# A fourth PSUM bank for the energies, a second context buffer, and a new order of small work in an attention and expert kernel

### Which function is being tuned?

```python
# attention, per batch b
q = ctx @ Wq.T + bq; k = ctx @ Wk.T + bk        # 512 x 128 each
p = softmax(q @ k.T)                            # 512 x 512
x = x + einsum('bln,bmn->blm', layernorm(x), p)
# feed-forward on layernorm(x): 8 routed experts (top 2 by sigmoid score + bias) and a shared one
scores = sigmoid(xt @ gate.T); sel = top_k(scores + expert_bias, 2)
routed = xt[token] * score                      # scaled rows, in bfloat16 for the experts
out = shared_expert(xt); out[token] += expert_e(routed)
x = x + out
```

### Which lines change?

The fourth energy tile goes to bank 7 (`EB`). To keep that bank's other uses apart, the gate waits for exps, the energies of the last batch wait for the first gate's read, and the ranks and positions of batch 0 move to later places in TensorE's and VectorE's order. The contexts alternate between two buffers, so that loads stand earlier in the queue, and the first context is loaded and used in halves. The addition of eps to the variances becomes a tensor_tensor with a constant tile. Experts 4 and 5 are loaded after the rows of batch 1 are sent.

```diff
+            ctxb_sb = stage_w.enter_context(nc.sbuf_tensor("ctxb_sb", [P, CC, L], F32))
+        EB = [S[2], S[0], S[1], GB]
...
# queue of loads
             def load_ctx(b):
-                if b >= 1:
-                    sp.wait_ge(proj_done, 2 * b)
-                sp.dma_start(ctx_sb[:, :, :], ctx_rows[b]).then_inc(ctx_in, 16)
+                if b == 0:
+                    for c in range(CC):
+                        sp.dma_start(ctx_sb[:, c, :], ctx_rows[b][:, c, :]).then_inc(ctx0_in[c], 16)
+                    return
+                if b >= 2:
+                    sp.wait_ge(proj_done, 2 * (b - 1))
+                sp.dma_start(ctx_of[b % 2][:, :, :], ctx_rows[b]).then_inc(ctx_in[b % 2], 16)
...
             load_ctx(0)
             sp.wait_ge(bqk_in, 32)
+            load_ctx(1)
             load_x(0)
             load_xt(0)
...
-            load_ctx(1)
+            load_ctx(2)
             load_x(1)
+            load_xt(1)
             load_x(2)
-            load_ctx(2)
-            load_xt(1)
+            load_ctx(3)
             load_x(3)
-            load_ctx(3)
             load_xt(2)
...
# GpSimd
+            nc.gpsimd.memset(eps[:, :], EPS).then_inc(const_made, 1)
...
             x_lo(2, T - 1, T)
+            pool.wait_ge(proj_done, 2 * B)
             load_experts(3, 4)
...
-            pool.wait_ge(swlo_ready, NC)
-            load_experts(4, 6)
             scale_rows(1)
             send_rows(1)
             rstds(3, var2, var2_ready, rstd2, rstd2_ready)
+            pool.wait_ge(swlo_ready, NC)
+            load_experts(4, 6)
...
# ScalarE
-                    nc.scalar.activation(p_sb[:, t, :], S[(2 + t) % 3][:, :], ACT.Exp,
+                    nc.scalar.activation(p_sb[:, t, :], EB[t][:, :], ACT.Exp,
...
# VectorE
-                nc.vector.tensor_scalar(var1[:, g], stat1[:, g, 1], EPS, None, ALU.add).then_inc(var1_ready, 1)
+                nc.vector.tensor_tensor(var1[:, g], stat1[:, g, 1], eps[:, :], ALU.add).then_inc(var1_ready, 1)
...
-                    nc.vector.reduce_max(negmax[:, g:g + 1], S[(2 + t) % 3][:, :], AX_X, negate=True).then_inc(max_ready, 1)
+                    nc.vector.reduce_max(negmax[:, g:g + 1], EB[t][:, :], AX_X, negate=True).then_inc(max_ready, 1)
...
-                nc.vector.tensor_scalar(var2[:, g], stat2[:, g, 1], EPS, None, ALU.add).then_inc(var2_ready, 1)
+                nc.vector.tensor_tensor(var2[:, g], stat2[:, g, 1], eps[:, :], ALU.add).then_inc(var2_ready, 1)
...
+            maxes(0)
             ln1_stats(0, 0, 2)
-            maxes(0)
+            sums(0)
             ln1_stats(0, 2, T)
-            sums(0)
             ln1_end(0)
...
-                if j == 2:
-                    positions(0)
                 maxes(j + 1)
...
                 if j >= 1:
-                    x_out(j - 1, 0, T)
+                    x_out(j - 1, 0, 2)
+                if j == 2:
+                    positions(0)
+                if j >= 1:
+                    x_out(j - 1, 2, T)
...
# TensorE
-                    if t == 3:
-                        pe.wait_ge(exp_done, g - 2)
-                    nc.tensor.matmul(S[(2 + t) % 3][:, :], qk_sb[:, 0, t * P:(t + 1) * P], qk_sb[:, 1, :],
+                    if t == 3 and b == B - 1:
+                        pe.wait_ge(expz_ready, 1)
+                    nc.tensor.matmul(EB[t][:, :], qk_sb[:, 0, t * P:(t + 1) * P], qk_sb[:, 1, :],
...
             def gate(b):
+                if b + 2 < B:
+                    pe.wait_ge(exp_done, T * (b + 3))
...
-            project(0, 0, 2)
+            for c in range(CC):
+                pe.wait_ge(ctx0_in[c], 16)
+                for i in range(2):
+                    if c == 0:
+                        pe.wait_ge(wqk_in[i], 16)
+                    mm = nc.tensor.matmul(S[i][:, :], wqk_sb[:, i, c, :], ctx_sb[:, c, :],
+                                          start=(c == 0), stop=(c == CC - 1))
...
-                if j == 2:
-                    ranks(0)
                 p_transpose(j, 2, T)
                 energies(j + 1)
                 attend(j, 0)
                 if j >= 1:
                     x_transpose(j - 1, 0, 2)
+                if j == 2:
+                    pe.wait_ge(exp_done, G)
+                    ranks(0)
```

More of the change, by code:

```diff
@@ L71, in build @@
         with ExitStack() as stage_w:
-            w_front = stage_w.enter_context(nc.sbuf_tensor("w_front", [P, E // 2, NC, HID], F32))
+            w_front = stage_w.enter_context(nc.sbuf_tensor("w_front", [P, 3, NC, HID], F32))
+            ctxb_sb = stage_w.enter_context(nc.sbuf_tensor("ctxb_sb", [P, CC, L], F32))
             sw13_sb = stage_w.enter_context(nc.sbuf_tensor("sw13_sb", [P, NC, 2 * HID], F32))
@@ L101, in build @@
         mhalf = sb("mhalf", [P, T])
+        eps = sb("eps", [P, T])
         rstd1 = sb("rstd1", [P, G])
@@ L182, in build @@
         xet_sb = xs3_sb[:, :, :, :].rearrange("p k t n -> p (k t n)")[:, 0:RING * N].rearrange("p (q c t) -> p q c t", c=NC, t=P)
+        ctx_of = [ctx_sb, ctxb_sb]
         row_of = [xnb_sb, xn_sb, xnb_sb, xn_sb]
@@ L209, in build @@
         xs_out = sem("xs_out")
-        ctx_in = sem("ctx_in")
+        ctx_in = [sem(f"ctx_in{i}") for i in range(2)]
+        ctx0_in = [sem(f"ctx0_in{c}") for c in range(CC)]
         xt_in = sem("xt_in")
@@ L364, in _ @@
             nc.gpsimd.memset(xs_sb[:, :, :, N:ROW], 0.0).then_inc(const_made, 1)
-            pool.wait_ge(const_made, 11)
+            pool.wait_ge(const_made, 12)
             nc.gpsimd.affine_select(out=ident_f[:, :], in_=ident_f[:, :], compare_op=ALU.not_equal, fill=1.0,
@@ L547, in scale_rows @@
                 if b == 0:
-                    act.wait_ge(const_made, 11)
+                    act.wait_ge(const_made, 12)
                 for t in range(lo, hi):
@@ L721, in ln1_end @@
                 g = slice(b * T, (b + 1) * T)
-                nc.vector.tensor_scalar(var1[:, g], stat1[:, g, 1], EPS, None, ALU.add).then_inc(var1_ready, 1)
+                if b == 0:
+                    dve.wait_ge(const_made, 12)
+                nc.vector.tensor_tensor(var1[:, g], stat1[:, g, 1], eps[:, :], ALU.add).then_inc(var1_ready, 1)
             def maxes(b):
@@ L772, in top2 @@
                     dve.wait_ge(small_in, 32)
-                    dve.wait_ge(const_made, 11)
+                    dve.wait_ge(const_made, 12)
                 ins = nc.vector.tensor_scalar(expz[:, :, :], GB[:, 0:T * E].rearrange("p (t e) -> p t e", e=E), 1.0,
@@ L1001, in project @@
             def project(b, lo, hi):
-                pe.wait_ge(ctx_in, 16 * (b + 1))
+                pe.wait_ge(ctx_in[b % 2], 16 * ((b + 1) // 2))
                 for i in range(lo, hi):
-                    if b == 0:
-                        pe.wait_ge(wqk_in[i], 16)
                     if b >= 1:
@@ L1009, in project @@
                     for c in range(CC):
-                        mm = nc.tensor.matmul(S[i][:, :], wqk_sb[:, i, c, :], ctx_sb[:, c, :],
+                        mm = nc.tensor.matmul(S[i][:, :], wqk_sb[:, i, c, :], ctx_of[b % 2][:, c, :],
                                               start=(c == 0), stop=(c == CC - 1))
@@ L1071, in ranks @@
                 if b == 0:
-                    pe.wait_ge(const_made, 11)
+                    pe.wait_ge(const_made, 12)
                 n = T + 1 if b == B - 1 else T
@@ L1112, in _ @@
             keep_warm(8, GB)
-            project(0, 0, 2)
+            for c in range(CC):
[5 more added lines that the diff above has]
+                                          start=(c == 0), stop=(c == CC - 1))
+                    if c == CC - 1:
+                        mm.then_inc(proj_done, 1)
             pe.wait_ge(ident_made, 3)
```

### What does the profiler show before the change?

One profiled execution on the slowest core, in us unless ns is written; L12 is line 12 of the kernel. 1 busy time (PEld: TensorE's weight loads), 2 busy tenths in 40 slices (PEclk: granted clock), 3 DMA queues, 4 the chain that ended last, 5 costly groups with the idle time before them and its releaser, 6 DMA issues.

```text
span 259.7 us, 4047 instructions
## 1 busy us (share of the span) xinstructions
PE 240.0 (92%) x1143; PEld 152.5 (59%) x1143; DVE 172.9 (67%) x445; ACT 112.0 (43%) x215; POOL 135.1 (52%) x167
## 2 busy tenths in 40 slices
PE   7889999699968999789999999998999999998994
PEld 2324775366636778666758786654445445685772
DVE  0175795888875889996727962357676776424993
ACT  2276726464237887531577221344644454210000
POOL 3019970683425898976479750016776776730000
PEclk9999999999997999999999999999999999999999
DMA  3893791199006702692026992878998993019994
GB/s 121 323 371 116 260 186 56 45 301 234 17 0 191 178 3 87 103 216 98 0 107 134 185 334 62 105 160 165 161 204 168 186 191 102 31 53 311 363 394 174
DMA packets 52084, 42.19 MB, mean 162 GB/s; under 512 B 30302, under 2 KB 42079, under 8 KB 52064
## 3 DMA queue, kind: packets, MB, share of 16 engines
q1 hardware_dynamic: 35808, 26.70, 35.7%
q0 software_dynamic: 9808, 14.95, 26.2%
q10 hardware_dynamic: 6448, 0.29, 2.4%
HBM read 29.14 MB, written 14.88 MB: 169 GB/s over the span
## 4 chain that ended last, share of the span: by engine, by line
PE 43%; DVE 20%; POOL 13%; issue 11%; ACT 5%; DMA 5%; SPq 1%; ACTq 1%; POOLq 1%; DVEq 0%
POOL pairs_y L493 10%; PE bank L1010 6%; PE bank L1034 3%; PE bank L1022 3%; PE bank L1224 3%; POOL rows_x L427 3%; PE bank L1098 3%; PE bank L1100 3%; PE bank L1099 3%; PE bank L1166 3%; PE bank L1168 3%; PE bank L1167 3%; DVE ptl_sb L743 2%; DMA w_sb<-pairs_y 2%; DVE x_sb L828 2%
## 5 line engine op out<-in xcount | busy, mean ns | idle before, releaser
L493 POOL DMA_INDIRECT pairs_y<-ye_sb,dest_i x39 | 39.3, 1007 | 36.9 <-DVE dest_i L946 26.4
L1224 PE MATMUL bank<-w_sb,xs_sb 128*128 x156 | 40.0, 379 | 0.5 <-DMA xs_sb<-rows_x 0.5
L427 POOL DMA_INDIRECT rows_x<-xs_sb,slot_i x32 | 32.3, 1009 | 12.5 <-issue 8.1
L1098 PE MATMUL bank<-ptl_sb,xth_sb 128*128 128x512 f32 (+1 forms) x72 | 29.4, 408 | 1.4 <-DVE x_sb L828 1.4
L951 DVE TENSOR_TENSOR he_sb<-ge_sb,bank 128x256 bf16<-128x256 f32 x39 | 16.4, 420 | 18.7 <-ACT ge_sb L661 18.4
L661 ACT ACTIVATE ge_sb<-bank 128x256 f32<-128x256 f32 x39 | 14.9, 383 | 29.6 <-PE bank L1224 22.0
L1100 PE MATMUL bank<-pth_sb,xtl_sb 128*128 128x512 f32 (+1 forms) x72 | 26.7, 371 | 0.0
L1099 PE MATMUL bank<-pth_sb,xth_sb 128*128 128x512 f32 (+1 forms) x72 | 26.6, 370 | 0.0
L1240 PE MATMUL bank<-w_sb,het_sb 128*128 x78 | 23.3, 380 | 1.3 <-DVE het_sb L956 1.2
L437 POOL TENSOR_TENSOR xtl_sb<-xt_sb,xth_sb 128x512 fp32r<-128x512 f32 x16 | 21.1, 1337 | 5.3 <-ACT xth_sb L572 5.3
L1022 PE MATMUL bank<-qk_sb 128*128 128x512 f32 x32 | 16.7, 646 | 6.7 <-ACT p_sb L514 5.8
(11 more groups left out here) (193 smaller groups left out, 545.0 us busy)
## 6 DMA issues: line engine op xcount, KB each, us to landing
x_sb<-x_dram SPq DMA_DIRECT2D x4, 1024.0 KB, 7.9
xt_sb<-x_t_dram SPq DMA_DIRECT2D x4, 1024.0 KB, 5.4
w_sb<-w_t_dram POOLq DMA_DIRECT2D x8, 512.0 KB, 9.1
w_sb<-pairs_y SPq DMA_DIRECT2D x16, 256.0 KB, 6.0
out_dram<-x_sb SPq DMA_DIRECT2D x16, 256.0 KB, 5.3
ctx_sb<-ctx_t_dram SPq DMA_DIRECT2D x4, 512.0 KB, 3.6
w_sb<-w_t_dram POOLq DMA_DIRECT2D x8, 256.0 KB, 9.9
rows_x<-wqk_sb SPq DMA_DIRECT2D x8, 136.0 KB, 5.1
```

Of the source, the lines that this page charges most:

```text
L427: pool.indirect_dma_start(out=rows_x, out_offset=bass.IndirectOffsetOnAxis(ap=slot_i[:, k, b * T + t:b * T + t + 1], axis=0), in_=rows_sb[ ...
L493: pool.indirect_dma_start(out=pairs_y, out_offset=bass.IndirectOffsetOnAxis(ap=dest_i[:, i:i + 1], axis=0), in_=ye_sb[:, i % YRING, :], in ...
L1098: nc.tensor.matmul(O[t % 2][:, m], xth_sb[:, c, cols], ptl_sb[:, c, m], start=(c == 0), stop=False)
L1224: mm = nc.tensor.matmul(HE[r][:, :], xet_sb[:, i % RING, c, :], w13_sb[:, bass.ds(experts[i], 1), c, :], start=(c == 0), stop=(c == NC - 1))
```

### How fast was the old version?

| what | value |
|---|---|
| time before, median of 3 runs | 262.01 us (261.64 to 262.58) |
| the profiled execution's own time | 261.46 us |
| its span | 259.7 us |
| TensorE matmul busy | 240.0 us, 92% |
| VectorE busy | 172.9 us, 67% |
| ScalarE busy | 112.0 us, 43% |
| GpSimd busy | 135.1 us, 52% |
| mean granted TensorE clock | 0.993 |

### What happened to the run time?

The kernel now needs 0.74% less time.

| kernel | median us | runs | ratio to before [95%] |
|---|---|---|---|
| before, beside it | 262.47 (261.64 to 266.10) | 10 | 1 |
| changed | 259.94 (259.29 to 261.28) | 10 | 0.9926 [0.9900, 0.9952] |

The change makes the kernel faster by 0.74%, about 1.9 us. The ratio and its interval compare fast executions alone, not the two medians, which lie 2.5 us apart. The profiled execution took 260.60 us (before: 261.46), its span is 258.9 us (259.7), and the mean granted clock is 0.991.

What follows compares the result with a forecast made beforehand. The prediction took TensorE to set the time where the change acts. Its terms, 5.8 + 0.9 + 0.4 + 1 - 3, sum to about 5 us saved, giving 257.0 us, range 254.3 to 260.2.

Steps and rivals of the forecast that it cites:

- Waits for exps gone, 5.8 us: Attention: TensorE's three waits of a batch's fourth energy tile for the first tile's exp go with a fourth bank, 5.8 us.
- Late positions give back 3 us: GpSimd, end of attention: batch 0's positions come later, four row sets precede batch 3's normalisation; 3 us taken back.
- The forecast's way to a slower kernel: Late positions hold normalisation by 8 us or more, TensorE stands and loses its clock again: 263 us; chance of slower 0.06.
- Full clock behind the longest wait, 0.9 us: Batch 3's fourth energy tile: 2.08 us after the longest wait, batch 2's 1.14; without the wait some 0.9 us goes.
- The addition of eps as tensor_tensor, 1 us: VectorE, batch 2: the 2.16 us addition on 128x4 elements should be short as tensor_tensor; 1 us counted.
- Start, 0.4 us: Start: VectorE takes the maxima before the statistics and the fourth tile waits for nothing; estimated 0.4 us.
- The expert stage behind it only starts earlier.: Behind the attention: the expert stage was claimed only to start earlier, with no term of its own in the sum.
- The moved expert loads cost nothing.: GpSimd: the expert loads that move were claimed to fit where it waits anyway, with no term in the sum.

### Why the time fell, and by less than forecast

**The main cause.** The kernel is faster because the fourth energy tile no longer waits for the first one's exp. With that tile put back into the first one's bank, and the rest of the change kept, the kernel took 264.2 us, 1% more than before: the bank is worth 4.5 us within the change. It is little faster because the rest of the change costs 2.6 us. One part of the loss is the order of GpSimd's queue: with the normalisation of batch 3 moved ahead of the sends that wait for the late positions the kernel took 256.6 us, 2.9 us less by the ratios. Another is at the end, where the rows of the last expert took 3.64 us to land in place of 2.10, for a cause that stays open. The forecast had the direction and both mechanisms, the bank and the late positions; its change of 5 us was two and a half times the measured 1.9.

**Waits for exps gone, 5.8 us.** Right as a mechanism. In the changed kernel TensorE waits for no exp before an energy tile, and with the old bank 4.8 us of such waits return.

**Late positions give back 3 us.** Right as a mechanism: GpSimd was expected to normalise batch 3 late because it must first send rows whose positions now come late. It idled 4.41 us for the positions, sent four row sets, and began at 85.28 us, where it could have begun at 75.98. The 2.9 us gained by moving the normalisation come from four executions, and agree with the 3 more closely than their interval (0.9754 to 0.9873) can show. That run does not part the late positions from the four sends, which stood ahead of the normalisation in the kernel before too. An estimate from the trace: GpSimd was free for the sends at 75.8 us and the last rows for them were scaled at 78.65, so with the positions at hand it would have normalised from about 81 us, ahead of the 84.0 at which the transposes could begin. The lateness, by this estimate, made TensorE stand; no run moves the positions alone.

The forecast's way to a slower kernel was that late positions hold this normalisation by 8 us or more. They did hold it, with the sends, by 9.3 us, and TensorE did lose its clock again; but the transposes that need the result could not have begun before 84.0 us, so TensorE stood only 2.2 us. The price of a held operation is what its user waits, not what it waits.

**Full clock behind the longest wait, 0.9 us.** This failed. The fall of the clock was counted as gone with the exp wait. It followed the longest stand of TensorE to its new place: the mean granted clock was 0.88 of 2.4 GHz from 72 to 86 us before and from 86 to 100 us after. The sixteen transposes that stood took 3.31 us, where they took 1.91 in the kernel before. With the normalisation first they took 1.91 us too, but the granted clock then fell to 0.91 from 100 to 120 us.

**The addition of eps as tensor_tensor, 1 us.** The step that failed is "as tensor_tensor it should be short". It took 2.21 us, before 2.16. The 128x4 elements are 0.16 us of work; the rest is a stand until GpSimd's two-input subtraction ends (99.94 and 99.91 us). The size of the stake may have been right: with the addition left out the kernel took 258.9 us, 1.2 us less by the ratios, but the intervals overlap, and the next two-input operation then stood 1.42 us. "GPSIMD Engine Reference" of the Trainium skill, section "Specifications", says that GpSimd shares its SBUF interfaces with VectorE and contends with VectorE instructions that have two SBUF inputs or run in a two-port mode. The trace agrees as far as it goes: a tensor_tensor stands as long as the tensor_scalar did, while with the addition left out an operation that reads PSUM, and a reciprocal, passed beside the same subtractions in 0.19 and 0.35 us.

**Start, 0.4 us.** The forecast gave this to VectorE's maxima ahead of its statistics and to a fourth tile that waits for nothing. No run isolates it, and single traces cannot show it. The traces of the two kernels have the first energies 2.9 us apart, which looks like much more. But the kernel before with nothing but an unused tile added also had them 2.7 us earlier in its trace, at no measurable gain (0.9968 [0.9924, 1.0012]): the first projection took 6.04 us in one execution and 3.67 in the other with the same instructions. The first context in halves, which the forecast did not count, left the time of the kernel before at 0.9989 [0.9949, 1.0028] when put into it alone; its lead became longer waits for exps.

**"The expert stage behind it only starts earlier."** This step failed most quietly, and by the traces it failed by the most: what the hand-overs behind the attention take was put at nothing. The lead over the kernel before is 4.3 us at the end of batch 3's transposes, 3.0 at the last row send, 2.8 at the first expert, 2.3 at the last expert-row send and 0.8 at the first load of gathered rows. From 105 us on, GpSimd's row sends, about 1 us each with 0.3 between, are the longest way (its share of the chain rose from 13% to 23%), and behind the last expert-row send the transfer takes 3.64 us in place of 2.10. The longer transfer is in all eight traced kernels with the change and in none of three without it. It is not a matter of the 16 bytes by which the new tile shifts the others, and not of the length of GpSimd's program: with either made as before it stayed. Its cause is open.

**The moved expert loads cost nothing.** No difference was measured: with them put back the ratio was 0.9934, with the change 0.9926.

**The sum.** By the runs the bank is worth 4.5 us, where the forecast had 6.7 for it (5.8 of waits and 0.9 of clock), and the rest of the change costs 2.6 us, where the forecast had 1.6 (3.0 less 1.0 for eps and 0.4 for the start). From the intervals of the ratios, these two measured figures are good to about 1.3 and 1.1 us, so the bank's terms were too large and the difference in the rest is not clear of the noise. The losses by stage are read from single traces; the longer landing, the hand-over to the experts, the second context buffer and the new order of loads were not isolated by a run.

### What carries over to other kernels?

Where a buffer is added to end a wait, look at the next thing that the freed engine will need, and at what stands ahead of it in its producer's queue: here the exchange of two steps on GpSimd gave another 2.9 us on top of the 1.9 us of the whole change. A small operation that takes ten times its work is cured by finding what it stands behind, not by another opcode of the same kind. And follow the lead of the changed kernel from stage to stage, up to the last hand-over, before the gain of one stage is called the gain of the kernel.

### What did the runs show of the hardware?

- Small VectorE operations with two SBUF inputs stood while GpSimd ran two subtractions with two inputs back to back, until the second ended: a 128x4 addition 2.21 us (0.16 when free), a 128x32 addition 1.42 and 3.25 us (0.19 when free). In the last case the record of VectorE begins 0.6 us before GpSimd's; what held it in that time is not shown.
- It goes both ways. In the kernel before, VectorE's four two-input 128x512 subtractions from 91.17 us took 3.59 us and the two of GpSimd beside them 3.44. In the changed kernel the same four, beside GpSimd's row sends from 83.11 us, took 2.50 us, and GpSimd's two, later and beside small operations, 2.55.
- The first projection, eight matmuls, took 3.7 and 6.0 us in two executions of the same instructions, with a granted clock of 1.00 in the records of each. Leads at the start of a trace are to be compared again some stages later.
- The landing of the last indirect send took 2.1 us in three kernels without the change and 3.5 to 4.1 us in eight with it, for the same send; no run here explains it.
